# An attention and mixture-of-experts kernel: the first diagonals built on chip, filler products in the prologue, and low parts on GpSimd

## The chip, the cores and the metric

The kernel runs on all 8 cores of one Trainium2 chip. Each core computes one of the 8 sequences by itself, with the same weights; the cores exchange nothing. The metric is device time in microseconds of the slowest core, so what counts is the core that ends last.

## The reference

For each sequence `x` (1024 tokens, 128 channels):

```python
x = x + attn(layernorm(x))
x = x + ffn(layernorm(x))

# attn: 8 heads of 16 channels, 33 strides s = -16..16
wp = silu(x @ w_wave + b_wave).reshape(l, 3, 8)
freq, phase, decay = sigmoid(wp[:,0])*15+1, tanh(wp[:,1])*16, sigmoid(wp[:,2])*9.5+0.5   # then the mean over heads
q = silu(x @ w_query + b_query).reshape(l, 8, 16)
sample_pos = centers + s * freq_avg + phase_avg       # valid where 0 <= sample_pos < l
idx = clip(int(sample_pos), 0, l - 1)
scores = (q . key_weight) * |s| * freq_avg * SCALE    # -inf where not valid
attn = softmax(scores) * exp(-|s| * freq_avg / decay_avg) * valid, divided by its sum
out = sum over s of x[idx] * attn
out = silu((out * sigmoid(silu(out @ w_se1 + b_se1) @ w_se2 + b_se2)) @ w_out)

# ffn: a shared expert and 8 experts of 512 hidden units, the best 2 of the 8 per token
shared = silu(x @ shared_w1.T) @ shared_w2.T
h = einsum('td,ehd->teh', x, experts_w1)
expert_out = einsum('teh,edh->ted', silu(h), experts_w2)
y = shared + sum over e of gates[:, e] * expert_out[:, e]
```

## The kernel before, in words

**Prologue.** `project` on TensorE turns `x` tile by tile (`turn_four`, L763), centres the wave weights (L779), spreads the vectors and computes the wave products of 8 tiles (L794). Ahead of it stands `warm_up`, two products whose result is thrown away (L769). VectorE's `first_norm` and GpSimd's root (L509) give mean and deviation, ScalarE normalizes (`xn`, L607). The turned `xn` (`turn_rows`) gives the queries (`queries`, L806 on TensorE, L620 and L621 on ScalarE), VectorE finishes them (`keyed`, L1072), TensorE sums them with the key (`sum_keys`, L813). The wave parameters become per-token numbers in `geometry` on VectorE (from L1088 on). In ScalarE's order the tanhs of the wave parameters stand behind `turned_rows(0)` and `weights_high(0)`.

**Weights in two parts.** Each of the 18 groups of expert weights (2 per expert) is loaded as `raw`, rounded to `w_hi` (ScalarE, L571) and its rest taken as `w_lo`. Groups 0 to 6 (`EARLY` of them) get the rest in the prologue, from TensorE (`weights_low_first`, L822 and L826) and a copy on ScalarE. Groups 7 to 9 get it in attention, by a subtraction on VectorE (`weights_low`, L1258) at the windows of `LOW_AT`; the last 8 during the experts, on GpSimd (L515). Raws live in tiles that later steps write over, so these steps wait for the rest of the raw's group (`weights_low_done`); among them is the second normalization (`xn2`, L1008), which writes over the raw of group 8.

**Attention without a gather.** Tokens are handled in 16 windows `j` of 64. For each window the samples that can be hit lie in 3 to 5 chunks of 128 rows: 72 slots in all, with `SLOTS_BEFORE` = 0, 3, 7, 11, 16, 21, ... Per slot TensorE makes exponents (`exponent`, L844, two products of 128x512: features times a diagonal), ScalarE takes the exponential (`exps`, L628), and TensorE multiplies the rows of `xn` by these weights (`product`, L864, of 32-channel strips). The features have two halves: `top_features` on VectorE (L1222) and `bottom_features` on ScalarE (L638); both need `away`, the end of a chain of ten short VectorE steps per tile of 128 tokens (`stage_of`, L1182 to L1213), one of which GpSimd does from tile 2 on (L538). Windows 0 to 3 get features before attention starts on VectorE's list; that of window 4 stands at the start of tile 3's chain, and so on.

**The diagonals.** The second operand of an exponent holds, for each of 64 tokens, the 8 head slopes of that token (`parts`, in high and low parts, from `slopes`, L1110 to L1118) on that token's row and zero elsewhere. Before the change they are all made by DMA on SyncE's queue: DRAM is cleared once with 4 transfers of 512 KB, `spread` (L380) scatters the 4 KB of a tile's parts with 4 transfers, and `load_diagonal` (L428) brings 512 KB back per window, into one of `ND` = 3 places. SyncE does in this order: `move_rows` (L419, L420; copies of `xn` shifted by some rows, needed by products from window 5 on), spread 0, loads 0 and 1, spread 1, load 2, then two loads of raws, spread 2 and load 3 and so on.

**The order.** Attention and experts are one written list, `plan`, that each engine walks and takes its own steps from: four slots of exponents, then the products of the four before. `HIGH_AT` and `LOW_AT` put weight parts behind windows, `CHAIN` puts the steps of the first half's second norm, its gates and its output at slots ("pe", 1, 39 is `post` part 1 of TensorE at slot 39; "pool", 4, 50 is GpSimd's root). The experts follow, with six products of 128x512 per unit (L931 to L933 and L947 to L953), by far most of TensorE's time.

## Time and profile before

| | before |
|---|---|
| median of 3 runs | 222.03 us (221.66 to 222.03) |
| profiled execution | 221.85 us |
| its span, slowest core (7) | 220.2 us |
| spans of all cores | 217.0 to 220.2 us |
| TensorE busy | 202.1 us, 92% |
| VectorE busy | 160.6 us, 73% |
| ScalarE busy | 157.2 us, 71% |
| GpSimd busy | 57.1 us, 26% |
| mean granted TensorE clock, core 7 | 0.983 of full speed |

In the profile PE is TensorE, PEld its weight loads, DVE VectorE, ACT ScalarE, POOL GpSimd and SP SyncE; "SPq" and "ACTq" mean their queues of DMA issues. L844 is line 844 of the kernel. The granted clock is given as a share of full speed. Times in a timeline count from the start of the span.

### The profile page before, as it was taken

To read this page: it belongs to the slowest core of one execution; us is meant where nothing else is said; L and a number is where in the kernel's file an instruction comes from. 1 tells how busy PE (TensorE), PEld (TensorE's weight loads), DVE (VectorE), ACT (ScalarE), POOL (GpSimd) and SP (SyncE) were. 2 spreads that over 40 slices of the span, in tenths; PEclk is the share of its full clock that TensorE was granted. 3 is DMA by queue.
4 is the path that set the end of the run, shared out by engine and by line. 5 is a ranking of instruction groups with operands and counts; after the bars stand their busy time and mean duration, and the time that the engine had idled before them with its cause. 6 is when DMAs were issued, how large, how long until landed. Compare 5 with 4: busy or idle time off the path is not lost.

```text
span 220.2 us, 4879 instructions; the slowest of 8 cores (217.0 to 220.2 us)
## 1 busy us (share of the span) xinstructions
PE 202.1 (92%) x1317; PEld 147.6 (67%) x1317; DVE 160.6 (73%) x405; ACT 157.2 (71%) x291; POOL 57.1 (26%) x53
## 2 busy tenths in 40 slices
PE   6997965689999899899899999999999999999993
PEld 2873424567777456667578668888887878888882
DVE  6635888879978955877379679999888556666662
ACT  2356385889997486786597777778677877777760
POOL 4305010210210100200024265459123203333332
PEclk9999797999999999999999999999999999999999
DMA  4999634667453233320546011102010211111301
GB/s 136 271 250 199 170 76 158 195 193 193 121 179 103 95 101 95 98 97 4 193 60 230 0 49 52 42 7 71 24 51 17 83 48 52 48 48 48 97 3 48
DMA packets 15053, 22.03 MB, mean 100 GB/s; under 512 B 6146, under 2 KB 7715, under 8 KB 15027
## 3 DMA queue, kind: packets, MB, share of 16 engines
q1 hardware_dynamic: 14497, 21.45, 34.9%
q10 hardware_dynamic: 530, 0.26, 0.4%
q8 instruction: 12, 0.20, 0.3%
q14 instruction: 14, 0.11, 0.2%
HBM read 18.01 MB, written 2.79 MB: 94 GB/s over the span
## 4 chain that ended last, share of the span: by engine, by line
PE 75%; DMA 7%; SPq 6%; issue 4%; DVE 3%; ACT 3%; DVEq 0%; ACTq 0%
PE bank L844 11%; PE bank L931 8%; PE bank L947 8%; PE bank L953 8%; PE bank L952 8%; PE bank L932 7%; PE bank L933 7%; PE bank L864 7%; SPq L380 3%; DMA diagonals<-parts 3%; DMA x_in<-in_x 2%; PE bank L763 2%; DMA operands<-diagonals 2%; PE bank L794 1%; PE bank L887 1%
## 5 line engine op out<-in xcount | busy, mean ns | idle before, releaser
L1363 DVE TENSOR_TENSOR operands<-weightT,operands 128x512 fp32r<-128x512 f32 x72 | 57.7, 811 | 24.7 <-ACT operands L708 23.1
L704 ACT ACTIVATE weightT<-bank 128x512 f32<-128x512 f32 x72 | 43.4, 603 | 19.1 <-PE bank L933 18.8
L844 PE MATMUL bank<-operands 128*128 128x512 f32 x144 | 40.9, 421 | 6.7 <-DMA operands<-diagonals 5.4
L708 ACT ACTIVATE operands<-bank 128x512 fp32r<-128x512 f32 x72 | 43.1, 599 | 0.0
L551 POOL TENSOR_TENSOR acc<-acc,work 128x512 f32<-128x512 f32 x15 | 27.2, 1813 | 54.8 <-DVE work L1386 54.7
L844 PEld LDWEIGHTS bank<-operands 128*128 128x128 f32 x144 | 26.3, 196 | 18.3 <-issue 13.7
L931 PE MATMUL bank<-xT_hi,w_hi 128*128 128x512 f32 x72 | 29.3, 407 | 0.5 <-ACT operands L708 0.5
L952 PE MATMUL bank<-operands,w_hi 128*128 128x512 f32 x72 | 28.7, 398 | 0.0
L947 PE MATMUL bank<-operands,w_hi 128*128 128x512 f32 x72 | 28.6, 397 | 0.0
L932 PE MATMUL bank<-xT_lo,w_hi 128*128 128x512 f32 x72 | 28.5, 396 | 0.0
L933 PE MATMUL bank<-xT_hi,w_lo 128*128 128x512 f32 x72 | 28.5, 396 | 0.0
L953 PE MATMUL bank<-operands,w_lo 128*128 128x512 f32 x72 | 28.5, 396 | 0.0
L628 ACT ACTIVATE weightT<-bank 128x512 f32<-128x512 f32 x42 | 23.1, 593 | 4.7 <-PE bank L844 3.7
L538 POOL TENSOR_SCALAR work<-columns,token 128x640 int16<-128x640 int16 (+1 forms) x6 | 7.1, 1183 | 45.8 <-DVE work L1189 45.8
L931 PEld LDWEIGHTS bank<-xT_hi,w_hi 128*128 128x128 f32 x72 | 13.6, 188 | 5.7 <-issue 2.8
L947 PEld LDWEIGHTS bank<-operands,w_hi 128*128 128x128 f32 x72 | 13.5, 188 | 3.5 <-issue 0.3
L933 PEld LDWEIGHTS bank<-xT_hi,w_lo 128*128 128x128 f32 x72 | 13.6, 188 | 3.3
L952 PEld LDWEIGHTS bank<-operands,w_hi 128*128 128x128 f32 x72 | 13.6, 188 | 3.2
L953 PEld LDWEIGHTS bank<-operands,w_lo 128*128 128x128 f32 x72 | 13.6, 189 | 3.2
L932 PEld LDWEIGHTS bank<-xT_lo,w_hi 128*128 128x128 f32 x72 | 13.6, 189 | 2.9
L515 POOL TENSOR_TENSOR w_lo<-sums,w_hi 128x512 fp32r<-128x512 f32 x4 | 5.8, 1462 | 28.1 <-DVE w_hi L1392 28.1
L638 ACT ACTIVATE operands<-work,less_kmin 64x640 fp32r<-64x640 bf16 (+2 forms) x16 | 12.4, 774 | 0.4
(223 smaller groups left out, 297.6 us busy)
## 6 DMA issues: line engine op xcount, KB each, us to landing
operands<-diagonals SPq DMA_DIRECT2D x16, 512.0 KB, 3.8
work<-gates_by_expert SPq DMA_DIRECT2D x16, 256.0 KB, 3.2
stage<-in_w SPq DMA_DIRECT2D x10, 256.0 KB, 7.2
diagonals<-operands SPq DMA_DIRECT2D x4, 512.0 KB, 9.1
sums<-in_w SPq DMA_DIRECT2D x4, 256.0 KB, 3.6
moved<-in_w SPq DMA_DIRECT2D x3, 256.0 KB, 7.3
diagonals<-parts SPq DMA_DIRECT2D x32, 4.0 KB, 2.5
moved<-xn SPq DMA_DIRECT2D x1, 420.0 KB
```

The source lines that it names most:

```text
L551: G.tensor_tensor(acc[:, half], acc[:, half], scaled[:, m % 2], ALU.add).then_inc(s["summed"], 1)
L628: nc.scalar.activation(weight_slots[n % len(weight_slots)], turn[n % NX][:], ACT.Exp).then_inc(s["weights_ready"], 1)
L704: nc.scalar.activation(hid[:, n % NHID], ups[n % len(ups)][:], ACT.Silu)
L708: nc.scalar.activation(hid_hi[:, m % 2, k], ups[n % len(ups)][:], ACT.Silu).then_inc(s["hidden_hi"], 1)
L844: ins = nc.tensor.matmul(turn[n % NX][:], features[:, j % NF, cols], diagonal[:, j % ND, a * NH * HB:(a + 1) * NH * HB], start=a == 0, sto ...
L931: nc.tensor.matmul(ps, w_hi[:, e, units], xT_hi[:, half], start=True, stop=False)
L932: nc.tensor.matmul(ps, w_hi[:, e, units], xT_lo[:, half], start=False, stop=False)
L933: nc.tensor.matmul(ps, w_lo[:, e, units], xT_hi[:, half], start=False, stop=True).then_inc(s["up_done"], 1)
L947: nc.tensor.matmul(ps, w_hi[:, g, units], hi, start=k == 0, stop=False)
L952: nc.tensor.matmul(ps, w_hi[:, g, units], lo, start=False, stop=False)
L953: nc.tensor.matmul(ps, w_lo[:, g, units], hi, start=False, stop=k == NHC - 1).then_inc(s["down_done"], 1)
L1363: V.tensor_tensor(hid_lo[:, m % 2, k], hid[:, n % NHID], hid_hi[:, m % 2, k].bitcast(F32), ALU.subtract).then_inc(s["hidden_lo"], 1)
```

## The change

- The diagonals of windows 0 and 1 (tile 0) come from the engines: TensorE spreads the slopes over the partitions (`spread_parts`), VectorE picks them (`select_parts`) and multiplies by a folded identity (`build_diagonal`) for window 0, GpSimd for window 1.
- SyncE starts with spread 1 and load 2; the shifted rows follow spread 2. A spread is two transfers instead of four, and the layout of the diagonals in DRAM has the two halves apart. `top_features` always fill the first 64 partitions, `bottom_features` the others.
- `warm_up` multiplies the zeroed diagonal (fp32r) instead of the identity (fp32): six products once the zeros are written, four ahead of `turn_rows(0)`, two ahead of `queries(0)` and two ahead of `sum_keys(0)`. VectorE clears one diagonal instead of two.
- `queries(0)` comes ahead of `weights_low_first(0)` on TensorE and ahead of `weights_high(1)` on ScalarE; the check that samples lie inside comes behind the slopes on VectorE.
- `EARLY` becomes 5: groups 5 to 9 get their high part on ScalarE and their low part on GpSimd within attention, at new windows.

```diff
-    EARLY, LATE = 7, 8
+    EARLY, LATE = 5, 8
     NSTAGED = NG - LATE
...
-    HIGH_AT = [1, 2, 3]
-    LOW_AT = [2, 3, 4]
+    HIGH_AT = [3, 5, 8, 9, 10]
+    LOW_AT = [4, 6, 9, 10, 11]
...
-    WARM_UPS = 2
+    WARM_FIRST, WARM_ROWS, WARM_SHORT = 6, 4, 2
...
         centring = sb("centring", [P, P])
+        twice = sb("twice", [P, 2, 2, HB])
+        fold = sb("fold", [P, HB])
+        selected = sb("selected", [P, 2, 2, NH])
         negated = sb("negated", [P, P], F32R)
...
+        def loads_up_to(j):
+            return j // ND + (j % ND >= 2)
+        def build_diagonal(eng, b, a):
+            to = diagonal[:, b, a * NH * HB:(a + 1) * NH * HB].rearrange("p (l h) -> p l h", h=NH)
+            return eng.tensor_tensor(to, fold[:].unsqueeze(2).broadcast_to([P, HB, NH]),
+                                     selected[:, b, a].unsqueeze(1).broadcast_to([P, HB, NH]), ALU.mult)
         def raw_arrived(eng, n):
...
             for b in range(2):
-                for f in range(2):
-                    row = (2 * (t % 2) + b) * P + (b ^ f) * HB
-                    to = bass.AP(tensor=diag_dram.tensor, offset=row * 2 * NH * HB,
-                                 ap=[[2 * NH * HB + NH, HB], [NH * HB, 2], [1, NH]])
-                    eng.dma_start(to, parts[b * HB:(b + 1) * HB, t, :, f, :].bitcast(F32)
-                                  ).then_inc(parts_out[t % 2], 16)
+                to = bass.AP(tensor=diag_dram.tensor, offset=(2 * (t % 2) + b) * 2 * P * NH * HB,
+                             ap=[[NH * HB + NH, HB], [HB * NH * HB, 4], [1, NH]])
+                eng.dma_start(to, parts[b * HB:(b + 1) * HB, t].rearrange("p a f h -> p (a f) h").bitcast(F32)
+                              ).then_inc(parts_out[t % 2], 16)
...
                 sp.wait_ge(s["zeroed"], 1)
-                for r in range(2):
-                    sp.dma_start(diag_dram[r], diagonal[:, 0].bitcast(F32)).then_inc(s["cleared"], 16)
+                for r in (2, 3):
+                    sp.dma_start(diag_dram[r], diagonal[:, ND - 1].bitcast(F32)).then_inc(s["cleared"], 16)
                 for n in range(FIRST_RAWS):
                     load_weights(n)
-                for r in range(2, 4):
-                    sp.dma_start(diag_dram[r], diagonal[:, ND - 1].bitcast(F32)).then_inc(s["cleared_odd"], 16)
+                for r in (0, 1):
+                    sp.dma_start(diag_dram[r], diagonal[:, ND - 1].bitcast(F32)).then_inc(s["cleared"], 16)
                 small = [(se1_w[:], w_se1), (se2_w[:], w_se2), (out_w[:], w_out), (gate_wT[:], gate_w),
...
                     t = j // 2
-                    sp.wait_ge(parts_out[t % 2], 64 * (t // 2 + 1))
+                    sp.wait_ge(parts_out[t % 2], 32 * ((t + 1) // 2))
                     if j >= ND:
                         sp.wait_ge(s["exponents"], SLOTS_BEFORE[j - ND + 1])
-                    sp.dma_start(diagonal[:, j % ND].bitcast(F32), diag_dram[2 * (t % 2) + j % 2]
+                    src = bass.AP(tensor=diag_dram.tensor, offset=(2 * (t % 2) + j % 2) * 2 * P * NH * HB,
+                                  ap=[[NH * HB, P], [P * NH * HB, 2], [1, NH * HB]])
+                    sp.dma_start(diagonal[:, j % ND].rearrange("p (a n) -> p a n", a=2).bitcast(F32), src
                                  ).then_inc(diag_loaded[j % ND], 16)
-                move_rows()
-                sp.wait_ge(s["cleared"], 32)
+                sp.wait_ge(s["cleared"], 64)
                 sp.wait_ge(s["parts_ready"], 1)
-                spread(sp, 0)
-                load_diagonal(0)
-                load_diagonal(1)
-                sp.wait_ge(s["cleared_odd"], 32)
                 spread(sp, 1)
-                for j in range(2, NJ):
-                    if j % 2 and (j + 1) // 2 < NT:
-                        t = (j + 1) // 2
-                        if t == NTH:
+                for t in range(1, NT):
+                    load_diagonal(2 * t)
+                    if t + 1 < NT:
+                        if t + 1 == NTH:
                             sp.wait_ge(s["parts_ready"], 2)
-                        for used in (2 * t - 4, 2 * t - 3):
-                            sp.wait_ge(diag_loaded[used % ND], 16 * (used // ND + 1))
-                        spread(sp, t)
-                    load_diagonal(j)
-                    if j == 2:
+                        if t > 1:
+                            for used in (2 * t - 2, 2 * t - 1):
+                                sp.wait_ge(diag_loaded[used % ND], 16 * loads_up_to(used))
+                        spread(sp, t + 1)
+                    if t == 1:
+                        move_rows()
+                    load_diagonal(2 * t + 1)
+                    if t == 1:
                         for n in range(NRAW, NSTAGED):
...
+                def weights_low_staged(n):
+                    g = USE[n]
+                    pool.wait_ge(s["weights_hi"], n + 1)
+                    G.tensor_tensor(w_lo[:, g, :], raw[n], w_hi[:, g, :].bitcast(F32),
+                                    ALU.subtract).then_inc(s["weights_lo_second"], 1)
                 def sampled(tiles):
...
                 sampled(slice(2, NT))
+                pool.wait_ge(s["parts_selected"], 1)
+                build_diagonal(G, 1, 0)
+                build_diagonal(G, 1, 1).then_inc(s["built_second"], 1)
                 for what, n in plan:
...
                         weights_low(n)
+                    elif what == "weights low":
+                        weights_low_staged(n)
                     elif what == "windows" and 2 <= n[0] < NT and n[1] == 0:
...
                 nc.scalar.activation(gap[:], minus_half[:, 0:NTH], ACT.Tanh)
+                for f in range(2):
+                    ins = copy(twice[:, :, f], ident[:].rearrange("p (b q) -> p b q", b=2))
+                ins.then_inc(s["twice_ready"], 1)
                 turned()
...
                 wave_parameters()
+                queries(0)
                 weights_high(1)
-                queries(0)
                 weights_low_first(0)
...
                 weights_low_first(1)
+                weights_low_first(2)
                 turned_rows(1)
                 weights_high(3)
-                weights_low_first(2)
                 queries(1)
+                weights_low_first(3)
                 for n in range(4, EARLY):
                     weights_high(n)
-                    weights_low_first(n - 1)
-                weights_low_first(EARLY - 1)
+                    weights_low_first(n)
                 for j in range(2):
...
                     for _ in range(n):
-                        nc.tensor.matmul(ps[:], ident[:], ident[:].unsqueeze(1).broadcast_to([P, 4, P]), start=True, stop=True)
+                        nc.tensor.matmul(ps[:], diagonal[:, ND - 1, 0:P], diagonal[:, ND - 1, 0:NH * HB], start=True, stop=True)
...
+                    pe.wait_ge(s["zeroed"], 1)
+                    warm_up(WARM_FIRST, turn[3])
                     pe.wait_ge(s["ident_ready"], 1)
-                    warm_up(WARM_UPS, turn[3])
                     pe.wait_ge(x_loaded[0], 16)
...
+                def spread_parts():
+                    pe.wait_ge(s["twice_ready"], 1)
+                    pe.wait_ge(s["parts_ready"], 1)
+                    for b in range(2):
+                        ins = nc.tensor.matmul(first_parts[:, b], twice[:, b].rearrange("p f q -> p (f q)"),
+                                               parts[:, 0].bitcast(F32), start=True, stop=True)
+                    ins.then_inc(s["parts_spread"], 1)
                 def weights_low_first(n):
...
                         pe.wait_ge(s["bottom_ready"], j + 1)
-                        pe.wait_ge(diag_loaded[j % ND], 16 * (j // ND + 1))
+                        if j == 0:
+                            pe.wait_ge(s["built_first"], 1)
+                        elif j == 1:
+                            pe.wait_ge(s["built_second"], 1)
+                        else:
+                            pe.wait_ge(diag_loaded[j % ND], 16 * loads_up_to(j))
                     if n >= NX:
...
                 project()
+                warm_up(WARM_ROWS, low_ps[1])
                 turn_rows(0)
+                warm_up(WARM_SHORT, low_ps[1])
+                queries(0)
                 weights_low_first(0)
-                queries(0)
+                warm_up(WARM_SHORT, low_ps[1])
+                sum_keys(0)
                 weights_low_first(1)
-                sum_keys(0)
+                spread_parts()
                 weights_low_first(2)
...
                 def zeros():
-                    for zero in (diagonal[:, 0], diagonal[:, ND - 1]):
-                        ins = V.memset(zero.bitcast(F32), 0.0)
-                    ins.then_inc(s["zeroed"], 1)
+                    V.memset(diagonal[:, ND - 1].bitcast(F32), 0.0).then_inc(s["zeroed"], 1)
                     V.memset(ones[:], 1.0).then_inc(s["ones_ready"], 1)
...
                     V.tensor_scalar(negated[:], ident[:], -1.0, None, ALU.mult).then_inc(s["negated_ready"], 1)
+                    seq(V.tensor_tensor(fold[:], ident[:, 0:HB], ident[:, HB:P], ALU.add))
...
                     step_of(V.tensor_tensor(at, at, over(centers[:, tiles], of), ALU.add))
-                    step_of(V.tensor_tensor(at, at, over(phase[:, tiles], of), ALU.add))
+                    seq(V.tensor_tensor(at, at, over(phase[:, tiles], of), ALU.add))
+                def inside(tiles):
+                    at, ok = pos[:, tiles], valid[:, tiles]
+                    seq.wait()
                     step_of(V.tensor_scalar(ok, at, 0.0, None, ALU.is_ge))
...
+                def select_parts():
+                    dve.wait_ge(s["parts_spread"], 1)
+                    for f in range(2):
+                        rows = slice(f * HB, (f + 1) * HB)
+                        ins = V.tensor_copy(selected[rows], first_parts[rows, :, :, f])
+                    ins.then_inc(s["parts_selected"], 1)
                 def top_features(j):
...
                 slopes(0)
+                inside(slice(0, 2))
                 extremes(slice(0, 2))
...
                     windows(0, i)
+                    if ROUND[i] == "stride":
+                        select_parts()
+                    elif ROUND[i] == "place":
+                        dve.wait_ge(s["parts_selected"], 1)
+                        build_diagonal(V, 0, 0)
+                    elif ROUND[i] == "half steps":
+                        build_diagonal(V, 0, 1).then_inc(s["built_first"], 1)
                 for j in range(2):
```

## Rows read from the trace of the kernel before

**Rows 1.** The page: head, and busy time of each engine.
```profile
span 220.2 us, 4879 instructions; the slowest of 8 cores (217.0 to 220.2 us)
...
PE 202.1 (92%) x1317; PEld 147.6 (67%) x1317; DVE 160.6 (73%) x405; ACT 157.2 (71%) x291; POOL 57.1 (26%) x53
```
**Rows 2.** The cores: span and mean granted clock of core 4.
```profile
core 4: 219.8 us, clock 0.969
```
**Rows 3.** Waits from 36 to 110 us, core 7: total, times, longest.
```profile
PE bank L844 <- DMA operands<-diagonals: 5.4, 3, 3.1
...
PE bank L883 <- DVE mix L1292: 1.1, 1, 1.1
```
**Rows 4.** Timeline of SyncE's queue, core 7: start, duration, issues.
```profile
22.04 0.82 SPq L419 DMA_DIRECT2D moved<-xn  x1
...
25.82 3.26 SPq L380 DMA_DIRECT2D diagonals<-parts  x4
```
**Rows 5.** Timeline of TensorE, core 7: start, duration, what.
```profile
1.90 3.75 PE L769 MATMUL bank<-ident 128*128 128x512 f32 x4 [1.90 <-POOL ident L492]
...
9.57 3.45 PE L794 MATMUL bank<-centred_w,acc 128*128 128x24 f32 x16
...
35.30 4.11 PE L844 MATMUL bank<-operands 128*128 128x512 f32 x10 [3.06 <-DMA operands<-diagonals]
...
51.70 2.11 PE L844 MATMUL bank<-operands 128*128 128x512 f32 x8
...
93.22 0.63 PE L763 MATMUL bank<-ident,stage 128*128 128x128 f32 x4 [0.75 <-DVE stage L1008]
```
**Rows 6.** Timeline of VectorE, core 7.
```profile
15.85 0.35 DVE L1088 TENSOR_REDUCE wave_sum<-mix 128x24 f32<-128x192 f32 x1 [0.99 <-ACT mix L600]
...
19.54 0.89 DVE L1072 SCALAR_TENSOR_TENSOR x<-weightT,x 128x512 f32<-128x512 f32 x1 [1.65 <-ACT x L621]
...
46.80 0.54 DVE L1222 TENSOR_SCALAR operands<-work,token 64x640 fp32r<-64x640 bf16 x1
...
74.46 0.69 DVE L1292 TENSOR_TENSOR mix<-mix,bank 128x512 f32<-128x512 f32 x1
...
91.96 1.12 DVE L1008 TENSOR_SCALAR stage<-x,mean_var,rstd 128x128 f32<-128x128 f32 x4 [0.25 <-DVE work L1204]
...
112.80 0.69 DVE L1363 TENSOR_TENSOR operands<-weightT,operands 128x512 fp32r<-128x512 f32 x1
...
116.96 1.48 DVE L1363 TENSOR_TENSOR operands<-weightT,operands 128x512 fp32r<-128x512 f32 x1 [0.23 <-ACT operands L708]
```
**Rows 7.** Timeline of TensorE, core 4.
```profile
7.63 0.63 PE L763 MATMUL bank<-ident,x_in 128*128 128x128 f32 x4 [2.30 <-DMA x_in<-in_x]
...
51.14 2.11 PE L844 MATMUL bank<-operands 128*128 128x512 f32 x8
```
**Rows 8.** Timeline of VectorE, core 4.
```profile
20.59 0.69 DVE L1072 SCALAR_TENSOR_TENSOR x<-weightT,x 128x512 f32<-128x512 f32 x1 [1.24 <-ACT x L621]
...
47.94 0.54 DVE L1222 TENSOR_SCALAR operands<-work,token 64x640 fp32r<-64x640 bf16 x1
```
**Rows 9.** Timeline of TensorE, core 1.
```profile
5.46 1.06 PE L763 MATMUL bank<-ident,x_in 128*128 128x128 f32 x4
...
8.14 2.05 PE L794 MATMUL bank<-centred_w,acc 128*128 128x24 f32 x16
...
11.48 1.09 PE L763 MATMUL bank<-ident,xn 128*128 128x128 f32 x4 [1.29 <-ACT xn L607]
```
**Rows 10.** Busy time from 9 to 10 us, core 0; granted clock third from the end.
```profile
9.00:10.00 1.00, 1.00 (x7) 1.00 (x6) 0.34 (x3) 0.41 (x2) 0.57 (x1) 0.50 0.91 188
```
**Rows 11.** Timeline of GpSimd, core 7.
```profile
90.23 1.26 POOL L509 TENSOR_TENSOR rstd<-var_eps,minus_half 128x4 f32<-128x4 f32 x1 [14.76 <-DVE var_eps L1004]
...
116.28 1.61 POOL L515 TENSOR_TENSOR w_lo<-sums,w_hi 128x512 fp32r<-128x512 f32 x1 [1.63 <-DVE w_hi L1392]
```
**Rows 12.** Groups by form, core 7: busy time, mean ns of one, idle before.
```profile
L1258 DVE TENSOR_TENSOR w_lo<-stage,w_hi 128x512 fp32r<-128x512 f32 x3 | 2.6, 857 | 0.0
```

16 lines of the change are left out of this document (5 added, 11 removed).

## The prediction

> **What bounds the kernel now.** I read the page and the cores first [rows 1, 2]: the run ends with core 7 (220.2 us), core 4 is 0.4 us behind it, and TensorE is busy for 92% of the span. The profiled execution took 221.85 us, so 1.65 us lie outside the span; it is 0.2 us under the median of 222.03, well inside the 0.2% that a measurement of this kernel can tell from no change (0.44 us).
>
> The waits of TensorE come next [rows 3]. In the stretch that holds attention it waits 5.4 us, three times, for the load of a diagonal from DRAM, and after that for nothing long: 1.1 us for VectorE's multiplication of `mix`, less for the rest. So the start of attention is set by transfers and the rest by TensorE's own work.
>
> SyncE's queue shows where the transfer's time goes [rows 4]. The four copies of shifted rows are issued from 22.0 us on. Only then, at 25.8, does the spread of the first tile's slopes go out. Then come landing, load, landing.
>
> TensorE's timeline [rows 5]: the first exponent product starts at 35.3 us after 3.1 us of idling, and the 17th slot, the first of window 4, starts at 51.70. From there TensorE is dense.
>
> The reader must see a fourth thing, VectorE's timeline [rows 6]. The row at 46.80 is the top feature of window 4; it ends at 47.34. From the `keyed` multiplication at 19.54 until then VectorE stands still nowhere for more than 0.3 us. So on core 7 the 17th slot could not have started before 47.4 with any diagonals: the load hides 4.3 us of VectorE. On core 4 the row ends at 48.48 and the slot starts at 51.14 [rows 7, 8]: only 2.6 us are hidden. That reserve is all that faster diagonals can give. Whatever VectorE gets added before that row is paid in full once they are fast.
>
> **The change part by part.**
>
> *Diagonals of tile 0 on chip, tile 1's spread first, the shifted rows after it.* This removes the three waits. Windows 0 and 1 need no DMA. The spread of tile 1 goes out right after `parts`, and its load has over 8 us until window 2. The load of window 3 waits for window 0's exponents, but has seven more slots to land. Shifted rows are first used by window 5. Each spread becomes two issues instead of four, with the same 4 KB of data in the same number of small pieces; a load becomes two pieces per partition. I cost all this at nothing, because before the change no load was waited for once attention ran (three waits in all, the first of 3.1 us [rows 3, 5]), and each load is issued two windows ahead. If that cover were gone a load would cost up to those 3.1 us. Gain: what lies between the slot and the top feature, 4.3 us on core 7 and 2.6 on core 4.
>
> *VectorE's additions before the feature of window 4 (A).* Two products of 128x512 with both operands in SBUF: alone such an operation takes 0.69 us and holds the next one back 0.6 [rows 6], so 1.2. Two copies of 64x32, each under the 0.35 of the reduction of `wave_sum` [rows 6]: about 0.25. They fall partly into gaps of 0.1 between dependent steps, -0.2. Sum 1.25. GpSimd makes the other diagonal at the same time, with two such operations of 1.3 to 1.6 us [rows 11]. Beside one of them a subtraction on VectorE took 1.48 instead of 0.69 us [rows 6]. So each may cost VectorE nothing, 0.8, or its whole length. I take 1.05 for the two, as VectorE has two products and several wide scalings there. A = 2.3, ends 1.25 and 3.85.
>
> Here a rule bears. The Trainium skill, page "SBUF — State Buffer", section "Who interferes with whom", says that GpSimd and a VectorE instruction with two SBUF inputs share a read interface and that the later of them is blocked entirely, not slowed. The row of 1.48 us agrees with it. By the rule alone A would be at its upper end, and the run 1.5 us longer than by the sum below.
>
> *Filler products and the new order of the prologue (E: how much earlier VectorE starts `keyed`).* The early clock differs by core. Core 1 ran its sixteen wave products in 2.05 us and then waited 1.3 us for `xn`; core 7 took 3.45 us for the same. Core 0's granted clock in that stretch is 0.50, the lower of the two levels, 1.2 GHz [rows 5, 9, 10]. On core 1 the transposes of `xn` start 6.0 us after x's. Added to that with durations of full speed: transposes 0.45, ScalarE's copy 0.6, first high part 0.55, tanhs 0.5, geometry from `wave_sum` to its end 2.15. `keyed` could start 10.3 us after x; the query product, now ahead of the low part, is done by then. Core 4 needs 12.96 [rows 7, 8], so E is 2.7 there if the clock is up. If it is down, the four fillers ahead of the transposes cost 1.7 us (ten cold products of that kind take 4.1 [rows 5]). Putting the query product first gives about 1.7 back, but the geometry waits behind the transposes in ScalarE's order. E is then -0.25 on core 4. Against it speaks that before the change TensorE was busy from 1.9 to 5.6 us too and core 7 still ran its wave products at the slow rate [rows 5]. I take 2.2, as the fillers fill exactly the holes that the timeline shows and nothing else in the change would lower the clock.
>
> *Five low parts moved to GpSimd (groups 5 to 9).* TensorE and ScalarE lose two pairs before attention. ScalarE then reaches the bottom features about 2 us earlier, which is no limit, as VectorE's come later. ScalarE gets two more high parts within attention, 0.6 us each; with 71% busy [rows 1] and idle stretches where those of windows 8 to 10 lie, nothing. VectorE loses 2.6 us in three subtractions [rows 12]. That must be set against its reserve, which is now used up: at `mix` (74.46 [rows 6]) VectorE made TensorE wait 1.1 us [rows 3] while still holding a reserve of 2.6 to 4.3. Losing 2.6 of it and 2.6 of work is even; two GpSimd subtractions ahead of that point hold VectorE for 0 to 0.8 each. I take 0.5 for both, ends 0 and 1.6.
>
> One place I did not expect: group 8's low part is behind slot 50 in GpSimd's order, and the root of `rstd2` is ahead of it in the same slot. That root starts at 90.23 us and ends at 91.49. VectorE's normalization at 91.96 now waits for group 8's low part, because it overwrites the raw of that group, and TensorE already waits for the normalization (0.75 us at 93.22) [rows 5, 6, 11]. One subtraction of 1.3 to 1.6 us comes between: 1.1 us on the path after what VectorE does meanwhile. Ends 0.7 and 1.4. Group 9's is over before ScalarE's part 6.
>
> **Sum for core 4**, which becomes the slowest. Feature 48.48 + 2.3 - 2.2 + 0.1 = 48.68 instead of the slot's 51.14: -2.46. Plus 0.5 and 1.1: -0.86. Span 218.9, with 1.65 outside it **220.6 us**. I forecast 220.5. Core 7 by the same sum with E = 2.7 (-4.7 + 1.6) ends at 217.1 and is not the last.
>
> **The rivals.**
>
> *Slower: the clock stays down on the slowest core.* Place: the transposes of `xn` behind four cold fillers. E = -0.25, span 218.9 + 2.45 = 221.4, time 223.0. It decides as soon as core 4's `keyed` is less than 0.9 us earlier relative to x. For it: core 7's slow wave products and core 0's granted clock of 0.50 right after equally long first fillers [rows 5, 10]. Against it: more TensorE work just there.
>
> *GpSimd blocks VectorE for its whole length.* A = 3.85 and 1.6 instead of 0.5 at `mix`: 2.65 us more, span 221.6, time 223.2. For it: the 1.48 us row. Against it: only some of VectorE's steps in tile 0's windows have two inputs, and the row is of a stretch in which each one has.
>
> *GpSimd costs nearly nothing.* A = 1.25, 0 at `mix`: 1.55 less, 218.9 us; with E = 2.7, 218.4.
>
> *The end does not move.* Diagonals come earlier and TensorE waits for VectorE's features instead, with the additions as large as the reserve: 221.9 us.
>
> **How the numbers follow.** Forecast 0.40 (own range 219.3 to 221.3); clock down 0.22; GpSimd blocks 0.13; GpSimd free 0.13; no movement 0.12. Faster: 0.37 of the forecast and all of the free case, 0.50. Same: the last case and edges, 0.14. Slower: 0.36. The unknown costs end at 217.4 (A 1.25, E 2.7, nothing on GpSimd) and 225.5 us (A 3.85, E -0.25, all of it blocked). A range of 218.3 to 223.4 leaves out the lower half of the free case and the tails of the two slow ones, about 2 in 10.
>
> **What the changed profile would show.** Right: no wait of the exponent products for a load; the first one near 32 us; a wait for VectorE's top feature at window 4's first slot; `keyed` 10 to 11 us after x on all cores and wave products in about 2 us; built diagonals of 0.7 to 1.5 us on VectorE; a longer wait of TensorE at the second normalization. The prediction is wrong if wave products still take 3.4 us on the last core, if VectorE's work from `keyed` to window 4's feature grows by far more or less than 2.3 us, or if TensorE does not wait there at all.

## The result

The changed kernel takes **229.43 us** (median of 9 runs, 228.97 to 230.65) against 221.76 us of the kernel before beside it (10 runs, 221.21 to 222.74). The ratio is **1.0345, 95% interval 1.0324 to 1.0365**: 3.4% slower, 7.7 us. I had forecast 220.5 us, a range up to 223.4, and faster as the likeliest sign. Both missed. The worst rival (223.2 us) covers a fifth of the loss. The kernel before took 221.8 to 223.0 us beside most of the experiments below, but 224.91 us beside experiments 9, 13 and 14, in whose traces the expert part takes 113.5 to 116.7 us on the eight cores at a granted clock of 0.94 to 0.99, where the two kernels here show 112.8 to 113.4 us at 0.99 to 1.00; so times in us are compared only within one such group.

The profiled execution took 229.04 us. Its cores, with span and mean granted clock:

```profile
core 1: 223.2 us, clock 0.943
core 3: 227.5 us, clock 0.967
core 5: 221.9 us, clock 0.954
```

Core 3 is the last one; it answers to core 4 of before, since x came at about the same time on both (7.75 and 7.63 us). TensorE's share fell from 92 to 89% of the span; ScalarE's is 69%.

```profile
PE 203.2 (89%) x1325; PEld 150.5 (66%) x1325; DVE 164.6 (72%) x406; ACT 156.7 (69%) x291; POOL 66.2 (29%) x60
```

TensorE's timeline on core 3 answers to [rows 5, 7, 9]. Columns: start, duration, line, operation, idle time before it and what ended that.

```profile
2.41 2.90 PE L795 MATMUL bank<-operands 128*128 128x512 f32 x6 [2.41 <-DVE operands L1056]
7.75 1.09 PE L789 MATMUL bank<-ident,x_in 128*128 128x128 f32 x4 [2.43 <-DMA x_in<-in_x]
```

The fillers run from 2.41 to 5.3 us, then TensorE idles until x is there. The sixteen wave products at 11.29 took 3.45 us, the slow rate. The profile's granted clock doesn't say so everywhere: in the stretch of slow wave products it reads 1.00 on core 3 (11.3 to 14.6 us) and 0.50 on core 4 (8.7 to 11 us). What speaks for the clock on core 3 is that products of three shapes are slow together: four transposes of x take 1.09 us, the wave products 3.45 and four fillers behind them 2.05, where a trace with twelve fillers (experiment 8) has 0.60, 2.05 and 1.17. From 30 us on, TensorE's waits on the same core, which answer to [rows 3]:

```profile
PE bank L905 <- ACT acc L652: 2.4, 1, 2.4
PE bank L924 <- DVE mix L1343: 2.4, 1, 2.4
PE bank L789 <- DVE stage L1053: 2.1, 1, 2.1
PE bank L862 <- ACT w_hi L595: 2.0, 1, 2.0
PE bank L885 <- ACT operands L661: 1.8, 1, 1.8
PE bank L885 <- ACT acc L652: 1.0, 1, 1.0
```

No wait for a load is left, so that part of the change does what it says. In their place stand waits for ScalarE and VectorE. The first four are of 2.0 to 2.4 us. The one for `acc` is new; two have at least doubled: for `mix` it was 1.1 to 1.2 us [rows 3], for the normalization at the end 0.75 [rows 5]. The waits at L862 and for `operands` (2.0 and 1.8 us) stand ahead of the first exponent product, where the load stood before: it starts at 37.49 us on core 3, against 36.05 on core 4 before.

VectorE on core 3, where it builds diagonals, and GpSimd beside it (answers to [rows 6, 11]):

```profile
29.15 1.10 DVE L1242 TENSOR_SCALAR work<-work,token 128x512 f32<-128x512 bf16 x1
30.17 1.55 DVE L381 TENSOR_TENSOR operands<-fold,selected 128x512 fp32r<-128x512 f32 x1
32.30 0.68 DVE L381 TENSOR_TENSOR operands<-fold,selected 128x512 fp32r<-128x512 f32 x1
```

```profile
28.86 2.31 POOL L381 TENSOR_TENSOR operands<-fold,selected 128x512 fp32r<-128x512 f32 x2 [2.94 <-DVE selected L1269]
57.16 1.58 POOL L534 TENSOR_TENSOR w_lo<-stage,w_hi 128x512 fp32r<-128x512 f32 x1 [3.42 <-ACT w_hi L595]
95.66 1.26 POOL L521 TENSOR_TENSOR rstd<-var_eps,minus_half 128x4 f32<-128x4 f32 x1 [16.19 <-DVE var_eps L1049]
96.91 2.60 POOL L534 TENSOR_TENSOR w_lo<-stage,w_hi 128x512 fp32r<-128x512 f32 x2
```

The one build that ran alone took 0.68 us, the one beside GpSimd 1.55; the scaling L1242 took 1.10 where before it took 0.55.

**Where the 7.7 us lie.** I cut the span of core 4 before and core 3 after at the same five events. Window 4's feature is VectorE's top feature; `experts` is TensorE's first expert product; `keyed` is the multiplication by the key (L1072 before, L1116 after). From the first expert product to the end it is 112.88 us in both, so nothing changed there.

| us | core 4 before | core 3 after | change | predicted |
|---|---|---|---|---|
| x's first transposes | 7.63 | 7.75 | +0.12 | 0 |
| from there to `keyed` | 12.96 | 13.33 | +0.37 | -2.2 |
| `keyed` to the end of window 4's feature | 27.89 | 31.38 | +3.49 | +2.3 |
| feature to window 4's first slot | 2.66 | 1.52 | -1.14 | -2.56 |
| that slot to the first expert product | 55.78 | 60.64 | +4.86 | +1.6 |
| sum | 106.92 | 114.62 | +7.70 | -0.86 |

The last interval splits once more, at the first product with `mix` and at the transposes of `xn2`. The columns of this view are a stretch, its length, busy time of each engine with instructions, TensorE's granted clock, and the transfers. Core 4 before, then core 3 after:

```profile
51.10:74.85 23.75, 22.55 (x289) 16.31 (x285) 21.12 (x50) 19.83 (x34) 3.34 (x3) 1.00 0.50 151
74.85:92.78 17.93, 16.27 (x172) 10.14 (x173) 12.23 (x34) 13.31 (x24) 1.44 (x2) 1.00 0.29 90
92.78:106.90 14.12, 12.89 (x168) 9.04 (x169) 9.61 (x38) 10.14 (x20) 0.00 (x0) 1.00 0.20 57
```

```profile
53.98:79.27 25.29, 22.89 (x284) 15.96 (x285) 22.46 (x50) 21.55 (x39) 7.62 (x6) 1.00 0.36 108
79.27:100.51 21.24, 17.68 (x172) 10.83 (x173) 13.10 (x34) 14.50 (x26) 4.05 (x4) 0.92 0.25 77
100.51:114.62 14.11, 12.85 (x168) 9.06 (x169) 9.61 (x38) 10.32 (x20) 0.00 (x0) 1.00 0.17 46
```

In the middle stretch TensorE runs the same 172 products and is busy 1.41 us longer, at a granted clock of 0.92. A narrower stretch behind the `mix` wait shows where:

```profile
79.27:82.50 3.23, 3.23 (x5) 0.51 0.00 0
```

Right behind the idle time of 2.4 us the granted clock is 0.51: the lower of the two levels, 1.2 GHz. So that wait costs twice, 1.2 us more of waiting and then slower products. The products are 1.41 us longer, but a wait of 0.44 us among them is gone: the whole middle stretch takes 20.3 us on the four cores of this run whose `mix` wait is 1.05 to 1.08 us, and 21.2 us on the four where it is 2.4. The low clock costs 0.9 us. Core 5 is one of the first four, with a wait of 1.06 us and no such stretch there; it has one behind the next long wait, of 2.10 us ahead of the transposes of `xn2`:

```profile
94.07:98.00 3.93, 3.93 (x12) 0.57 0.25 40
```

### The profile page after: what moved, and what is told of

It is laid out like the page before. It is cut to its first block, busy times and chain, and to the rows that moved or that the text cites. A ratio compares the mean times of both kernels' runs of the same rounds, so it can differ in the third digit from the quotient of the medians.

```text
span 227.5 us, 4878 instructions; the slowest of 8 cores (221.9 to 227.5 us)
## 1 busy us (share of the span) xinstructions
PE 203.2 (89%) x1325; PEld 150.5 (66%) x1325; DVE 164.6 (72%) x406; ACT 156.7 (69%) x291; POOL 66.2 (29%) x60
## 4 chain that ended last, share of the span: by engine, by line
PE 71%; DVE 13%; issue 7%; DMA 3%; ACT 3%; POOL 1%; DVEq 1%; ACTq 0%; POOLq 0%
PE bank L885 11%; PE bank L972 8%; PE bank L988 7%; PE bank L993 7%; PE bank L994 7%; PE bank L974 7%; PE bank L973 7%; PE bank L905 6%; DMA x_in<-in_x 3%; PE bank L789 2%; PE bank L821 1%; PE bank L924 1%; DVE work L1246 1%; PE bank L928 1%; PE bank L933 1%
## 5 line engine op out<-in xcount | busy, mean ns | idle before, releaser
L885 PEld LDWEIGHTS bank<-operands 128*128 128x128 f32 x144 | 26.5, 198 | 15.2 <-issue 10.7
L993 PE MATMUL bank<-operands,w_hi 128*128 128x512 f32 x72 | 28.7, 399 | 0.0
L972 PEld LDWEIGHTS bank<-xT_hi,w_hi 128*128 128x128 f32 x72 | 13.6, 188 | 5.7 <-issue 2.8
L988 PEld LDWEIGHTS bank<-operands,w_hi 128*128 128x128 f32 x72 | 13.5, 188 | 3.5 <-issue 0.3
L974 PEld LDWEIGHTS bank<-xT_hi,w_lo 128*128 128x128 f32 x72 | 13.6, 188 | 3.3
L993 PEld LDWEIGHTS bank<-operands,w_hi 128*128 128x128 f32 x72 | 13.6, 189 | 3.2
L994 PEld LDWEIGHTS bank<-operands,w_lo 128*128 128x128 f32 x72 | 13.6, 189 | 3.2
L973 PEld LDWEIGHTS bank<-xT_lo,w_hi 128*128 128x128 f32 x72 | 13.6, 189 | 2.9
```

Of the source, the lines that this page charges most:

```text
L885: ins = nc.tensor.matmul(turn[n % NX][:], features[:, j % NF, cols], diagonal[:, j % ND, a * NH * HB:(a + 1) * NH * HB], start=a == 0, sto ...
L972: nc.tensor.matmul(ps, w_hi[:, e, units], xT_hi[:, half], start=True, stop=False)
L973: nc.tensor.matmul(ps, w_hi[:, e, units], xT_lo[:, half], start=False, stop=False)
L974: nc.tensor.matmul(ps, w_lo[:, e, units], xT_hi[:, half], start=False, stop=True).then_inc(s["up_done"], 1)
L988: nc.tensor.matmul(ps, w_hi[:, g, units], hi, start=k == 0, stop=False)
L993: nc.tensor.matmul(ps, w_hi[:, g, units], lo, start=False, stop=False)
```

## The experiments

Ratios are against the kernel before beside the runs of each kernel on the same chip, with the 95% interval; a second median is that of the kernel before there. The ratio on record and the quotient of the two medians can differ by up to 0.4% (1.0233 and 1.019 in experiment 4). The difference of two ratios below is uncertain by 0.6% where the changed kernel is one of the two, and by about 0.8% else.

**1. Only the diagonals (diag_only).** The changed kernel with the windows of the high and low parts, the fillers and the order of the queries as before.

```diff
-    EARLY, LATE = 5, 8
+    EARLY, LATE = 7, 8
...
-    HIGH_AT = [3, 5, 8, 9, 10]
-    LOW_AT = [4, 6, 9, 10, 11]
+    HIGH_AT = [1, 2, 3]
+    LOW_AT = [2, 3, 4]
...
-                    pe.wait_ge(s["zeroed"], 1)
-                    warm_up(WARM_FIRST, turn[3])
                     pe.wait_ge(s["ident_ready"], 1)
+                    warm_up(2, turn[3])
```

> The change's diagonals alone (on chip for tile 0, new layout and order on SyncE's queue): the low parts are made as before (groups 0 to 6 in the prologue, 7 to 9 on VectorE) and the filler products and the order of the first queries are as before. Theory: VectorE's work from the keyed multiplication to window 4's top feature grows from 27.8 to about 31.4 us, as in the changed kernel, and only 0.9 to 2.9 us of reserve stood against it, so the run is 1 to 2.5 us slower than before: 223.5 us. From the first slot of window 4 to the first expert product it stays within 1 us of the 55.65 of before. Rival, that VectorE's lateness itself causes the 4 to 5 us lost after that slot: 226 to 227 us. Rival, that the additions are hidden: 221 us or less.

Measured: 225.58 us against 223.04, ratio 1.0115 [1.005, 1.0181]. From `keyed` to window 4's feature it is 30.7 to 31.6 us on the cores, as in the whole change. The `mix` wait is 2.0 to 2.1 us although GpSimd makes no low part of a staged group in it, and the wait ahead of `xn2` is 0.75 to 0.80. From window 4's first slot to the first expert product it is 56.7 to 58.0 us, up to 2.3 more than the 55.65 that I expected it to keep within 1 us of. So the diagonals alone lose: what VectorE gets is more than the reserve they free, and the `mix` wait follows from the reserve that is used up.

**2. Without the low parts (no_lows).** The windows of the high and low parts as before, all else as changed.

> The changed kernel with only the low parts undone: groups 0 to 6 in the prologue, 7 to 9 as subtractions on VectorE at the old windows. Theory: the stretch from window 4's first slot to the first expert product falls from about 60.5 back to 56 to 57 us, because GpSimd's five subtractions (held VectorE steps, the root's order) and ScalarE's two more high parts are gone, so the run is 225 to 226 us instead of 229.4. Rival, that the loss after that slot comes from VectorE being late: 228.5 us or more.

Measured: 225.99 against 223.04, 1.0128 [1.0077, 1.018]. From the `mix` multiplication to the first expert product it is 32.9 to 33.8 us and not 35.3 to 37.0. The low parts are worth 2.2 of the 3.4%, the largest part that one such step takes away.

**3. Without the fillers (no_fill).** `ident` products as before, no others.

> The changed kernel without its filler products: the two products of the identity at the start as before, none ahead of the turned rows, the queries and the key sums. The new order of the queries stays. Theory: on cores that run the wave products slowly the four fillers cost 1.7 us on the path to the geometry, and these are the last cores, so keyed starts 11.5 to 12.5 us after x on them instead of 13.3 to 14.5, and the run is 227.5 to 228 us. Rival, that the fillers raise the clock and help the last core: slower than 229.4, up to 231 us.

Measured: 228.03 against 223.04, 1.0215 [1.0162, 1.0268]. The fillers don't help; the changed kernel is, if anything, 1.3% worse with them, although its warm cores reach `keyed` 10.7 us after x. On the slow ones of no_fill it is 11.4 to 13.5 us. The parts don't seem to add up: with the low parts away the same fillers cost 0.1% (1.0128 less 1.0115), and without fillers the low parts cost 1.0% and not 2.2 (1.0215 less 1.0115). Both of the smaller differences also hold the new order of the first queries, and the gap of 1.2% is hardly more than its uncertainty.

**4. The low parts alone, on the kernel before (b_lows).**

```diff
-    EARLY, LATE = 7, 8
+    EARLY, LATE = 5, 8
...
+                    elif what == "weights low":
+                        weights_low_staged(n)
```

> The kernel before with only the low parts changed: groups 0 to 4 in the prologue, 5 to 9 with the high part on ScalarE and the low part on GpSimd at the new windows. Theory: the second normalization waits 1.3 us longer for group 8's low part behind the root, ScalarE's two more high parts and GpSimd's holds cost 1 to 2 us more, so 224 to 225 us. Rival, that the low parts cost only where VectorE is already late: 222 to 223 us.

Measured: 227.33 against 223.04, 1.0233 [1.015, 1.0317]. `mix` wait 2.15 us, wait ahead of `xn2` 2.1, from `mix` to the experts 35.2 to 37.0 us, on every core; before window 4 nothing moves (27.5 to 28.2).

**5. The same windows, but VectorE subtracts (b_lows_dve).**

> The kernel before with groups 5 to 9 handled within attention at the new windows, as in the change, but their five subtractions on VectorE instead of GpSimd. Theory, that GpSimd's part (the root's order and the held VectorE steps) is most of the cost of the moved low parts: the second normalization waits 0.8 us as before instead of 2.1, and the run is 2 to 3 us faster than with GpSimd (1.023 times before), at about 1.010. Rival, that ScalarE's two more high parts and the later windows are most of it: 1.018 or more.

Measured: 225.77 against 222.04, 1.0187 [1.0149, 1.0224]. The wait ahead of `xn2` is 0.88 and not 2.1, the rest stays: `mix` wait 2.07, 34.6 to 35.5 us from `mix` to the experts. So of the 2.3% most isn't GpSimd: the rival of my expectation holds. (VectorE carries two subtractions more here than before, which the changed kernel's VectorE doesn't, so the shares aren't cleanly split.) It is the work that two more high parts and five later subtractions put between windows 3 and 11, into the engines that feed TensorE. ScalarE's rows show a part of it, the high parts. Core 4 before, behind the `mix` product, then core 3 after:

```profile
80.86 0.69 ACT L673 ACTIVATE stage<-bank,se_b 128x512 f32<-128x512 f32 x1 [0.83 <-PE bank L887]
81.44 0.65 ACT L651 ACTIVATE sums<-sums 128x544 f32<-128x544 f32 x1
```

```profile
86.21 0.69 ACT L696 ACTIVATE stage<-bank,se_b 128x512 f32<-128x512 f32 x1 [0.91 <-PE bank L928]
86.79 0.62 ACT L595 ACTIVATE w_hi<-stage 128x512 fp32r<-128x512 f32 x1
87.32 0.64 ACT L674 ACTIVATE sums<-sums 128x544 f32<-128x544 f32 x1
```

A high part now stands ahead of the exponentials (`acc`) that TensorE takes next, and TensorE's wait for them is 0.97 us instead of 0.43. The next high part, at 93.56, makes a wait of 0.47 us for `weightT` where there was none. That is 1.0 us between `mix` and the transposes of `xn2`, and b_lows_dve has it too: 19.1 us there against 17.9, with 0.1 of it at `xn2`.

**6. Group 8's low part one window earlier (low8).** In the changed kernel:

```diff
-    LOW_AT = [4, 6, 9, 10, 11]
+    LOW_AT = [4, 6, 9, 9, 11]
```

> The changed kernel with group 8's low part behind window 9 instead of 10, and so ahead of the root of the second norm on GpSimd; all else the same. Theory: TensorE's wait for the second normalization falls from 2.1 us to 0.8 to 1.0, and the run from 229.4 to 228.2 us. Rival, that the wait has another cause: it stays at 2.1 us and the run at 229.4.

Measured: 227.41 against 222.04, 1.0244 [1.021, 1.0278]. The wait ahead of `xn2` falls from 2.11 to 0.91 us. That was the one place in the low parts that I had predicted with its size (1.1 us), and undoing it gives about 1% back (228.2 us expected).

**7. The fillers and the queries alone, on the kernel before (b_fill).**

> The kernel before with the filler products of the change and its order of the first queries (six zero products once the zeros are written, four ahead of the turned rows, two ahead of the queries, two ahead of the key sums; one diagonal cleared instead of two). Diagonals and low parts as before. Theory: on cores that run the wave products slowly keyed starts 13.3 to 14.5 us after x, as in the changed kernel, against 11.6 to 13.5 before; the reserve of the loads takes up to 2 us of it, so the run is 0 to 1 us slower: 222.5 us. Rival, that the clock is up on all cores: 220.5 us or less.

Measured: 223.69 against 222.04, 1.0072 [1.0045, 1.0098], more than the 0 to 1 us that I expected. Three cores reach `keyed` 10.7 to 11.8 us behind x and end at 216.1 to 217.8 us. The five others take 13.6 to 14.4 us and end up to 221.6. On those the wave products still take 3.45 us. TensorE on core 1, one of them:

```profile
2.41 2.90 PE L769 MATMUL bank<-operands 128*128 128x512 f32 x6 [2.41 <-DVE operands L1015]
6.67 1.08 PE L763 MATMUL bank<-ident,x_in 128*128 128x128 f32 x4 [1.36 <-DMA x_in<-in_x]
10.46 3.45 PE L795 MATMUL bank<-centred_w,acc 128*128 128x24 f32 x16
13.73 2.05 PE L769 MATMUL bank<-operands 128*128 128x512 f32 x4
```

**8. Twelve fillers ahead of x (b_first12).** As 7, with twelve instead of six.

```diff
-    WARM_FIRST, WARM_ROWS, WARM_SHORT = 6, 4, 2
+    WARM_FIRST, WARM_ROWS, WARM_SHORT = 12, 4, 2
```

> The kernel before with the filler products and the order of the queries (which gave 1.0072), but twelve fillers ahead of x and not six, so that TensorE hardly idles before x arrives. If the idle time between the fillers and x's arrival keeps the clock low on the cores whose x is late, the wave products now take 2.0 to 2.3 us on all cores, keyed is 10.7 us behind x on all, and the slowest core is 2 to 3 us faster than with six (about 0.995). If the clock does not follow from that, cores still show wave products of 3.45 us and keyed 13 to 14 us behind x, and x's transposes are up to 1 us later where x came early: 1.005 to 1.012.

Measured: 221.45 against 222.01, 0.9979 [0.9953, 1.0004]. Core 1 again:

```profile
2.41 5.25 PE L769 MATMUL bank<-operands 128*128 128x512 f32 x12 [2.41 <-DVE operands L1015]
7.50 0.60 PE L763 MATMUL bank<-ident,x_in 128*128 128x128 f32 x4
9.41 2.05 PE L795 MATMUL bank<-centred_w,acc 128*128 128x24 f32 x16
11.30 1.17 PE L769 MATMUL bank<-operands 128*128 128x512 f32 x4
```

The wave products take 2.04 to 2.29 us on all eight cores, and `keyed` comes 9.0 to 10.7 us behind the transposes of x (at 15.8 to 18.4 us). So twelve fillers do lift the rate. Six are over at 5.3 us, and where x comes at 6 us or later the rate is the slow one. Twelve close that gap, but they also make the busy stretch longer, 5.25 us for 2.90; which of the two does it isn't separated here. Idle time isn't the whole story: with six fillers core 6 had x at 5.10 us, no idle time, and still 3.45 us; and in the kernel before cores 5 and 6 went straight from 3.75 us of products to x at 5.45 us and had 3.45 us too.

**9. The changed kernel with twelve (a_first12).**

> The changed kernel with twelve fillers ahead of x and not six. By the theory that the loss of 3.4% is VectorE's additions ahead of window 4 (3.4 us), the low parts (3.7 us or more) and, on the slowest core, the low clock of the prologue (2.6 us), this takes the last away: wave products of 2.0 to 2.3 us on all cores, keyed at 16 to 18.4 us, and a slowest core of 223 to 224.5, ratio 1.018 to 1.024 against the kernel before. If the clock of the prologue does not matter for the end, it stays at 1.03 or above.

Measured: 1.02 [1.0157, 1.0243] (229.79 against 224.91). That ratio is 1.4% less than 1.0345. The time in us didn't fall, as this is one of the slower groups, but its trace shows the gain: the wave products take 2.04 to 2.45 us on all cores, and the last core reaches the first expert product at 111.9 us, against 114.62 in the changed kernel. What six fillers leave of the slow prologue costs the changed kernel 2.7 to 3 us, on the cores that end last. The rest of the loss, 2%, stays with a fast prologue.

**10. A busy GpSimd and nothing else (b_pool).** The kernel before with two products of 128x512 on GpSimd behind the first `parts`, into a buffer that nobody reads.

```diff
+                pool.wait_ge(s["parts_ready"], 1)
+                for a in range(2):
+                    G.tensor_tensor(unused[:, a].rearrange("p (l h) -> p l h", h=NH),
+                                    ident[:, 0:HB].unsqueeze(2).broadcast_to([P, HB, NH]),
+                                    ident[:, 0:NH].unsqueeze(1).broadcast_to([P, HB, NH]), ALU.mult)
```

> The kernel before with two products of 128x512 added on GpSimd right behind the first parts, with SBUF operands, into a buffer that nobody reads; VectorE's own work is unchanged. It prices what a running GpSimd costs VectorE by itself. If GpSimd blocks VectorE for its length, the time from keyed to the end of window 4's top feature grows from 27.8 us by 1.0 to 1.6 on every core; if it is nearly free, by under 0.3 and what VectorE itself got in the change (four instructions) makes the whole A of 3.2 to 3.6. Rows of VectorE in that stretch should show one or two instructions stretched from 0.6 to 1.1 or more. The total time should hardly move (within 0.3%), as those cores still have a reserve of 2.3 us or more.

Measured: 222.7 against 222.01, 1.004 [1.0013, 1.0068]. `keyed` to window 4's feature grows from 27.8 to 29.0 to 29.4 us: 1.2 to 1.6. GpSimd and VectorE on core 3:

```profile
22.30 2.09 POOL L560 TENSOR_TENSOR unused<-ident 128x512 f32<-128x512 f32 x2 [1.05 <-DVE parts L1124]
```

```profile
22.14 0.19 DVE L1145 TENSOR_TENSOR some<-valid 128x32 f32<-128x32 f32 x1
22.43 0.97 DVE L1146 TENSOR_SCALAR valid<-some 128x34 f32<-128x34 f32 x1
23.51 0.93 DVE L1147 TENSOR_TENSOR some<-valid,strides 128x34 f32<-128x34 f32 x1
24.36 0.18 DVE L1148 TENSOR_TENSOR valid<-valid,falling 128x34 f32<-128x34 f32 x1
```

A VectorE operation of 0.18 us becomes one of 0.97, even one with a single tensor as input. Both end about where a GpSimd operation ends: 1.5 of GpSimd's 2.1 us are lost to VectorE. And this in a place where I read 2.3 us or more of reserve: it still cost 0.4%. On two cores, 1 and 7, the hold used the reserve up: window 4's first slot comes 1.4 us behind the feature, the `mix` wait is 2.1 us, and from that slot to the first expert product it is 57.9 us, where cores with about 3 us or more between feature and slot have 1.1 and 55.7. So a reserve used up costs at `mix` too, with none of the other parts of the change.

**11 to 13. The shifted rows later, nothing added (b_moved, b_moved2, b_moved3).** Can the reserve be had without VectorE's additions? On the kernel before I took the row copies out from ahead of spread 0: behind load 2 (b_moved); behind load 3, with the raws of groups 8 and 9 (b_moved2); behind load 3, the raws staying behind load 2 (b_moved3, shown).

```diff
-                move_rows()
                 sp.wait_ge(s["cleared"], 32)
...
+                    if j == 3:
+                        move_rows()
```

> The kernel before with one change of order on SyncE's queue: the four copies of shifted rows behind spread 0, loads 0 and 1, spread 1 and load 2, instead of ahead of them. Nothing is added on any engine. Theory: the first load lands 1.9 us earlier, and the first slot of window 4 moves up by what was in reserve against the third tile's away step (0.9 to 2.9 us by core), so the run is 0.8 to 1.8 us faster than before, the best kernel so far. Rival, that VectorE or ScalarE sets the start of window 4 already on the last core: within 0.3 us of before.

> The kernel before with the four copies of shifted rows (and the raws of groups 8 and 9) issued behind load 3 and not ahead of the first spread: nothing is added to VectorE or GpSimd. My theory of the earlier trial of this kind (2.1% slower) is that the copies and raws between load 2 and spread 2 made load 3 late. If so, no load is now waited for longer than before, the first exponents start near 32 us, window 4's first slot is bound by VectorE's top feature (1 us or less behind it), and the run is 2 to 3 us faster than before on the slowest core (0.986 to 0.991). The rival: the wait only moves to another load (window 2 or 3), and the run is as long as before or longer (0.998 to 1.02).

> The kernel before with the four copies of shifted rows alone moved behind load 3; the raws of groups 8 and 9 keep their place behind load 2. If what held the last trial was ScalarE's wait for a raw that came 6 us later, no high part waits now, the first exponents start near 32 us, window 4's first slot is 0.2 to 1.5 us behind its top feature, and the slowest core ends 1.5 to 3 us earlier: 0.987 to 0.994. The rival: another transfer of the same queue becomes late (load 2 or 3, or the rows for window 5), and the ratio is 0.998 to 1.01.

Measured: 1.0211 [1.0176, 1.0246] (226.7 against 222.04), 1.006 [1.0036, 1.0085] (223.33 against 222.01) and 0.9967 [0.993, 1.0005] (224.54 against 224.91). The first is a clear miss of my expectation, and the other two miss the gain that I expected (1 to 1.4% and 0.6 to 1.3%): what came is their rival, a wait moved elsewhere. On b_moved's core 6 the first exponents do start earlier, at 32.01 us (33.79 before), but then TensorE waits for the loads of windows 2 and 3:

```profile
38.75 0.70 PE L844 MATMUL bank<-operands 128*128 128x512 f32 x2 [2.13 <-DMA operands<-diagonals]
48.65 1.19 PE L844 MATMUL bank<-operands 128*128 128x512 f32 x2 [6.53 <-DMA operands<-diagonals]
```

In the second, ScalarE stood at a high part whose raw was now behind the row copies. ScalarE on core 2, around it:

```profile
44.36 0.83 ACT L638 ACTIVATE operands<-work,less_kmin 64x640 fp32r<-64x640 bf16 x1 [1.37 <-DVE work L1213]
48.80 0.63 ACT L571 ACTIVATE w_hi<-stage 128x512 fp32r<-128x512 f32 x1 [3.62 <-DMA stage<-in_w]
49.88 1.06 ACT L628 ACTIVATE acc<-bank 128x512 f32<-128x512 f32 x2
```

With the raws back in place that wait is gone and the result is at the edge of a gain. But window 4's slot still comes 2.2 to 5.9 us behind VectorE's feature (2.4 to 4.7 before), not the 0.2 to 1.5 I expected: on core 7 TensorE waits twice for loads, 5.2 us in all, and 1.6 us for a bottom feature of ScalarE's. Each wait that goes only uncovers the next.

**14. Both gains on the kernel before (b_best).** Experiments 8 and 13 together.

> The kernel before with twelve fillers ahead of x, four and two times two further on, the queries ahead of the low part (0.998 by itself), and the shifted rows alone behind load 3. If the two gains add up, keyed is at 16 to 18.4 us on all cores, the slot of window 4 follows its top feature at once at 44.5 to 47.2, and the slowest core ends near 216 to 217 us: a ratio of 0.98 to 0.988. If the row copies' place gives nothing, it is as b_first12, 0.998.

Measured: 223.92 against 224.91, **0.9967 [0.9941, 0.9992]**: 0.3% faster than the kernel before, about a quarter of the least that I expected, but the only kernel here whose interval lies below 1. Its last core reaches the first expert product at 105.75 us, and so does that of b_first12: in these two traces the later row copies add nothing. On core 6 the waits for loads are still the longest:

```profile
PE bank L846 <- DMA operands<-diagonals: 6.5, 4, 3.3
PE bank L885 <- DVE mix L1295: 1.4, 1, 1.4
```

## Why the prediction was wrong

The view of the kernel before was right in its outline: start of attention set by loads, a reserve of 2.6 us on core 4, anything that VectorE gets ahead of window 4 paid in full. The sum built on it missed by 8.6 us (+7.70 where it said -0.86), in four of its terms.

- **The clock of the prologue (E), taken as 2.2 us, measured -0.4 on the slowest core: 2.6 us.** This step failed in kind, not in size: the rate of the prologue stayed low, and that is the first rival. I wrote that the fillers "fill exactly the holes that the timeline shows". They don't reach from 5.3 us to x at 7.75 us. On cores 1, 2 and 5, where x is there at 5.1 us and the wave products take 2.04 to 2.27, `keyed` comes 10.7 to 10.8 us behind x, near the 10.3 worked out; the end of the run is set by the others. a_first12 shows what it costs: 1.4%, or 2.7 us up to the first expert product. The row that spoke against my value, core 7's slow wave products after as long a busy stretch [rows 5], stood in the text and I gave it 0.22.
- **VectorE's additions (A), taken as 2.3, measured 3.49: 1.2 us.** The mechanism was right. The instructions themselves shift the ones behind them by 1.25 us, as I took. The holds by GpSimd are 1.4 us (0.87 on the build, 0.55 on L1242; b_pool by itself 1.2 to 1.6) where I took 1.05. The other 0.8 I had not seen. It stands in b_fill too, which has no additions (28.3 to 28.7 us against 27.8 to 28.1): 0.7 of it lies between `keyed` and tile 0's first window step, where small operations of VectorE are stretched (0.68 us for 0.23 on the second check of `valid`). GpSimd's six steps on the sample positions run there. Core 4 before, then core 3 after:

```profile
19.50 0.52 POOL L527 TENSOR_TENSOR pos<-token,strides 128x198 f32<-128x198 f32 x1 [7.57 <-DVE token L1101]
```

```profile
21.32 0.83 POOL L546 TENSOR_TENSOR pos<-token,strides 128x198 f32<-128x198 f32 x1 [9.26 <-DVE token L1145]
```

  Before, GpSimd started 1.1 us ahead of `keyed`, while VectorE waited 1.24 us for ScalarE; now it starts 0.2 us behind it and meets VectorE's own work all along. That GpSimd is the cause is likely by these rows; no run separates it.
- **Feature to slot, taken as 0.1, measured 1.5: 1.4 us.** I took VectorE's top feature as the only gate. ScalarE in its own order is another. On core 3 it waits 3.32 us for the input of the bottom feature, then has that, the exponential of the sums and the exponentials of older slots still to do before TensorE can take the product in front of window 4:

```profile
50.69 0.83 ACT L661 ACTIVATE operands<-work,less_kmin 64x640 fp32r<-64x640 bf16 x1 [3.32 <-DVE work L1262]
52.10 0.66 ACT L674 ACTIVATE sums<-sums 128x544 f32<-128x544 f32 x1 [0.58 <-DVE sums L1300]
52.66 1.07 ACT L652 ACTIVATE acc<-bank 128x512 f32<-128x512 f32 x2
```

  The same 1.5 us stands on all eight cores of the changed kernel, and 1.4 us is the least on any core of the other runs. The reserve on core 4 was 1.15 us, not 2.6.
- **Attention from window 4 on, taken as +1.6, measured +4.86: 3.3 us.** The part that I had located, the root ahead of group 8's low part, came as predicted: +1.32 us of waiting ahead of `xn2` for 1.1, and low8 undoes it. At `mix` I took 0.5; the wait grew by 1.2. diag_only shows that 0.9 of it comes without any of the low parts (b_pool agrees): VectorE's reserve was also `mix`'s cover, and I had called losing it "even" against the three subtractions. The other 0.3 is a step of VectorE that takes 0.68 us for 0.32, at 77.85, beside GpSimd's subtraction for group 7. Two costs I had at nothing. The high parts on ScalarE, hidden in its "idle stretches", stand there right ahead of exponentials that TensorE needs: 1.0 us. And the clock, which fell for about 3 us behind a wait of 2.1 to 2.4 us: 0.9 us on six of the eight cores between `mix` and the experts, behind the `mix` wait or the one for `xn2` (on core 1 behind both). These make 4.5 of the 4.86; the last 0.4 are two groups of exponents, at 57.06 and 63.40, that took 2.25 and 2.33 us for 2.11, and their cause I didn't find.

What came as said: first exponents near 32 us on the cores with fast wave products (31.4 to 32.2 us on cores 1, 2 and 5), no wait for a load in attention of the changed kernel, spreads of two issues without harm, a build of 0.68 us alone, the wait at the second normalization, and that GpSimd holds VectorE. On that last point the rule of the Trainium skill, page "SBUF — State Buffer", section "Who interferes with whom", that the later of the two is blocked entirely and not slowed, gives the size better than my middle value: b_pool's two held operations end with GpSimd's. I had drawn on it for operations with two SBUF inputs only. The same section also counts `tensor_scalar` among those that can take the shared ports, and the traces agree: L1146 (0.97 for 0.18 us) and L1242 (1.10 for 0.55) have one tensor input and are held as well.

The rivals one by one. "Clock down" was true on five of eight cores. "GpSimd blocks" was nearly true (A 3.49 for 3.85). Each had its price as if it came alone, 223.0 and 223.2. Together, with the smaller reserve and the longer waits, they make 229. The range had left their sum to a tail; the unknowns at their ends went to 225.5 (by their own terms 225.7), still 4 us short, and the gate of ScalarE (1.4 us), the high parts (1.0) and the clock behind the waits (0.9) are most of that: terms at or near nothing in my sum.

What stays open: why core 6 with x at 5.10 us had slow wave products; whether twelve fillers help by closing the gap or by being more; and what one high part less on ScalarE would give back by itself, as no run moves the high parts alone.

## What to carry to other kernels

A reserve is the smallest distance over all engines that feed the bottleneck, read each in its own program order; an engine "71% busy" that stands in order behind a late input is a gate, too. Work taken from a prologue and put into the dense part is paid there, on engines with idle time as well, once their reserve is what covers the next step. Fillers for the clock should be judged on the core where the real input is latest: six that ended before it cost 0.7%, twelve that reached to it cost nothing that could be measured.

## What the runs showed of the hardware that I had not expected

- An idle time of TensorE in the middle of dense work was followed by about 3 us of products at a granted clock of 0.51 to 0.57, or not, by its length. The wait ahead of the `mix` product stands in all 16 traces of this case, on 8 cores each. Where it was 1.86 us or less (66 cores), the stretch up to `xn2` was never longer for it. Where it was 1.92 to 2.16 us, it was 0.8 to 0.9 us longer on 21 of 43 cores. Where it was 2.40 to 2.43 us, on 18 of 19.
- A granted clock of 1.00 in the record of the first 15 us doesn't mean that the products are fast: 3.45 us for sixteen wave products stand beside 1.00 on core 3 and beside 0.50 on core 4.
- GpSimd holds VectorE operations of one tensor input too, from 0.18 to 0.97 us.
- The order of a queue of transfers has no free places: of three new places for four row copies, one made TensorE wait 6.5 us for a load and another ScalarE 3.6 us for a raw.
